# Edges over 128 partitions, and edge scatters and gathers issued from a straight-line program

### What is the reference?

```python
# layer 0: sorted by src, gathers the row of dst
score = a_s[:, src] + a_d[:, dst] + aw_e[:, None] * elem[None, :] + ab[:, None]
w = jnp.exp(-jax.nn.relu(score / 20.0))
pooled = jax.vmap(lambda wi, fi: seg(wi[:, None] * fi))(w, feats[:, dst])
row_sum = jax.vmap(lambda wi: seg(wi))(w)
...
# layer 1: sorted by dst, gathers the row of src, softmax over the edges of a node
alpha = jax.nn.leaky_relu(a_src[src] + a_dst[dst], NEG_SLOPE)
ex = jnp.exp(alpha - amax[dst])
denom = jax.ops.segment_sum(ex, dst, num_segments=N)
```

### What does the change do?

The edges lie in 128 partitions x 391 columns (127 full partitions and 343 edges in the last). The 48 places without an edge get a bin that no bin number equals, and slots behind the sorted records. The staging copies and the hardware loops around the scatters and gathers are gone: each column is sent straight from the records, the indices are cast once by VectorE for the whole stage, and GpSimd's program is unrolled. Scatters no longer wait for earlier ones. In edges 0 GpSimd waits per step of two tiles instead of per four steps; in edges 1 the wait stays one per turn.

```diff
-EC = NE // NP
+EC = -(-NE // P)
+ELAST = NE - (P - 1) * EC
...
-SCATTERS = EC // 16
-SCATTERS_EARLY = 17
+SCATTERS_EARLY = 272
+NOWHERE = 200.0
...
-def scatter_records(nc, pool, to, row, record, stage_row, stage_rec, s_stage, s_scat, begin, end):
-    def scatter(half, i, staged):
-        at = i * 16 + half * 8
-        nc.gpsimd.tensor_copy(stage_row[:, half, :], row[:, bass.ds(at, 8)]).then_inc(s_stage, 1)
-        nc.gpsimd.tensor_copy(stage_rec[:, half], record[:, bass.ds(at, 8), :]).then_inc(s_stage, 1)
-        wait_alone(pool, s_stage, staged + 2 * half + 2)
-        for j in range(8):
-            pool.indirect_dma_start(
-                out=to, out_offset=bass.IndirectOffsetOnAxis(ap=stage_row[:, half, j:j + 1].bitcast(U32), axis=0),
-                in_=stage_rec[:, half, j, :], in_offset=None).then_inc(s_scat[half], 16)
+def scatter_records(pool, to, row, record, s_scat, begin, end):
+    for t in range(begin, end):
+        pool.indirect_dma_start(
+            out=to, out_offset=bass.IndirectOffsetOnAxis(ap=row[:, t:t + 1].bitcast(U32), axis=0),
+            in_=record[:, t, :], in_offset=None).then_inc(s_scat[t % 2], 16)
     for half in range(2):
-        scatter(half, begin, 0)
-    with pool.Fori(1, end - begin) as i:
-        for half in range(2):
-            wait_alone(pool, s_scat[half], i * 128)
-            scatter(half, i + begin, i * 4)
-    for half in range(2):
-        pool.wait_ge(s_scat[half], 128 * (end - begin))
+        pool.wait_ge(s_scat[half], 16 * ((end - half + 1) // 2 - (begin - half + 1) // 2))
...
-        src = m.sb("src", [NP, EC], I32)
+        src = m.sb("src", [P, EC], I32)
...
+            for t in (src, dst, wgt):
+                nc.vector.memset(t[:, ELAST:], -1).then_inc(s_none, 1)
...
-            o.done(nc.vector.tensor_copy(bin_of0[:], rest[:]))
+            o.done(nc.vector.scalar_tensor_tensor(bin_of0[:], whole[:], -NOWHERE, rest[:], ALU.mult, ALU.max))
...
 # edges 0, GpSimd
-            with pool.Fori(1, G0_N // RING) as i:
-                for half in range(2):
-                    wait_alone(pool, s_agg, (i - 1) * RING + (half + 1) * RING // 2)
-                    gather(i, half, i * 2 + half + 1)
+            pool.wait_ge(s_idx, 1)
+            for s in range(G0_N):
+                if s >= RING:
+                    wait_alone(pool, s_agg, s - RING + 1)
+                for j in range(2):
+                    pool.indirect_dma_start(
+                        out=rows[:, s % RING * 2 + j, :], out_offset=None, in_=k["table"],
+                        in_offset=bass.IndirectOffsetOnAxis(ap=rec[:, s * 2 + j, 0:1].bitcast(U32), axis=0)
+                    ).then_inc(s_rows[s % RING], 16)
...
 # edges 1, GpSimd
-            def step(i, j, u):
-                if not known(i) or i >= RING:
+            pool.wait_ge(s_idx, 1)
+            for i in range(TURNS):
+                j = (i - 1) % RING
+                if i >= RING:
                     wait_alone(pool, s_agg, i - RING + 1)
-                nc.gpsimd.tensor_copy(index[:, j, :], rec[:, bass.ds(i * TG, TG), 0:1].rearrange("p a b -> p (a b)")
-                                      ).then_inc(s_idx, 1)
-                wait_alone(pool, s_idx, i + 1)
                 for q in range(TG):
                     pool.indirect_dma_start(
                         out=rows[:, j, q, :], out_offset=None, in_=k["table1"],
-                        in_offset=bass.IndirectOffsetOnAxis(ap=index[:, j, q:q + 1].bitcast(U32), axis=0)
+                        in_offset=bass.IndirectOffsetOnAxis(ap=rec[:, i * TG + q, 0:1].bitcast(U32), axis=0)
                     ).then_inc(s_rows[j], 16)
```

More of the change, by code:

```diff
@@ L104, in rank_count_bins @@
     for j in range(n):
-        o.done(o.eng.tensor_scalar(junk[:, j], bins, iota[0:NP, bass.ds(b + j, 1)], 0.0, ALU.is_equal, ALU.add,
+        o.done(o.eng.tensor_scalar(junk[:, j], bins, iota[0:bins.shape[0], bass.ds(b + j, 1)], 0.0, ALU.is_equal, ALU.add,
                                    accum_out=cnt[:, bass.ds(b + j, 1)]))
@@ L114, in rank_bases @@
     o.settle()
-    o.done(o.eng.tensor_tensor_scan(start, one[0:NP, 0:nbins], groups, 0.0, ALU.mult, ALU.add))
+    o.done(o.eng.tensor_tensor_scan(start, one[0:groups.shape[0], 0:nbins], groups, 0.0, ALU.mult, ALU.add))
     o.settle()
@@ L129, in rank_slots_bins @@
     for j in range(n):
-        o.done(o.eng.tensor_scalar(masks[:, j], bins, iota[0:NP, bass.ds(b + j, 1)], None, ALU.is_equal))
+        o.done(o.eng.tensor_scalar(masks[:, j], bins, iota[0:bins.shape[0], bass.ds(b + j, 1)], None, ALU.is_equal))
     o.settle_alone()
@@ L155, in turn_starts @@
     pe.wait_ge(s_col, 2 * done + 1)
-    nc.tensor.transpose(ps_column[0:nbins, 0:NP], start[0:NP, 0:nbins], ident[0:NP, 0:NP]).then_inc(s_row, 1)
+    n = start.shape[0]
+    nc.tensor.transpose(ps_column[0:nbins, 0:n], start[:, 0:nbins], ident[0:n, 0:n]).then_inc(s_row, 1)
     pe.wait_ge(s_col, 2 * done + 2)
@@ L290, in stage_project0 @@
         assert G0_BINS % RB == 0
-        src = m.sb("src", [NP, EC], I32)
[L293 to L301, removed]
+        src = m.sb("src", [P, EC], I32)
+        dst = m.sb("dst", [P, EC], I32)
+        wgt = m.sb("wgt", [P, EC])
+        key = m.sb("key", [P, EC])
+        whole = m.sb("whole", [P, EC])
+        rest = m.sb("rest", [P, EC])
+        slot = m.sb("slot", [P, EC])
+        mask = m.sb("mask", [P, RB, EC], BF16)
+        running = m.sb("running", [P, RB, EC])
+        ones = m.sb("ones", [P, EC])
         iota_g = m.sb("iota_g", [P, G1_N])
@@ L304, in stage_project0 @@
         column = m.sb("column", [P, 1])
[L306 to L315, removed]
+        bin_of0 = m.sb("bin_of0", [P, EC], BF16)
+        bin_of1 = m.sb("bin_of1", [P, EC], BF16)
+        record0 = m.sb("record0", [P, EC, 4])
+        row0 = m.sb("row0", [P, EC], I32)
+        cnt = m.sb("cnt", [P, P])
+        prefix = m.sb("prefix", [P, P])
+        total = m.sb("total", [P, P])
+        groups = m.sb("groups", [P, P])
+        start = m.sb("start", [P, P])
+        first = m.sb("first", [P, P])
         pad = m.sb("pad", [P, 4 * G0_TILES])
@@ L318, in stage_project0 @@
         zrow = m.sb("zrow", [P, D])
-        stage_row = m.sb("stage_row", [NP, 2, 8], I32)
-        stage_rec = m.sb("stage_rec", [NP, 2, 8, 4])
         st = m.sb("st", [NP, TN, 6])
@@ L365, in stage_project0 @@
         s_const = m.sem("const")
+        s_none = m.sem("no_edges")
         s_x = m.sem("x")
@@ L375, in stage_project0 @@
         s_rows = m.sem("rows_known")
-        s_stage = m.sem("staged")
         s_scat = [m.sem(f"scattered{i}") for i in range(2)]
@@ L412, in _ @@
         def _(sp):
+            sp.wait_ge(s_none, 3)
             for t, s in ((src, a["src"]), (dst, a["dst"]), (wgt, a["edge_weight"])):
-                sp.dma_start(t[:], s.rearrange("(p c) -> p c", p=NP)).then_inc(s_edges, 16)
+                sp.dma_start(t[0:P - 1, :], s[0:(P - 1) * EC].rearrange("(p c) -> p c", p=P - 1)).then_inc(s_edges, 16)
+                sp.dma_start(t[P - 1:P, 0:ELAST], s[(P - 1) * EC:NE].rearrange("(p c) -> p c", p=1)).then_inc(s_edges, 16)
             sp.dma_start(k["x"][:], a["x"].rearrange("(p t) d -> p t d", p=NP)).then_inc(s_x, 16)
@@ L426, in _ @@
             sp.wait_ge(s_pad, 3)
-            sp.dma_start(k["sorted0"].rearrange("(p t) f -> p (t f)", p=P), pad[:]).then_inc(s_fill, 16)
+            sp.dma_start(k["sorted0"][0:P * G0_TILES, :].rearrange("(p t) f -> p (t f)", p=P), pad[:]).then_inc(s_fill, 16)
             sp.dma_start(k["expert_in"].rearrange("(t p) d -> p t d", p=P),
                          spread(zrow[:].unsqueeze(1), P, X_N, D)).then_inc(s_fill, 16)
-            sp.dma_start(k["sorted1"].rearrange("(p t) f -> p (t f)", p=P), pad1[:]).then_inc(s_fill, 16)
+            sp.dma_start(k["sorted1"][0:P * G1_N, :].rearrange("(p t) f -> p (t f)", p=P), pad1[:]).then_inc(s_fill, 16)
             sp.sem_inc(s_tab, 16)
@@ L460, in _ @@
             pool.wait_ge(s_fill, 48)
-            scatter_records(nc, pool, k["sorted0"], row0, record0, stage_row, stage_rec, s_stage, s_scat, 0, SCATTERS)
+            scatter_records(pool, k["sorted0"], row0, record0, s_scat, 0, EC)
         @block.scalar
@@ L533, in _ @@
             o.done(nc.vector.memset(ones[:], 1.0))
-            dve.wait_ge(s_edges, 48)
+            dve.wait_ge(s_edges, 96)
             dve.wait_ge(s_const, 8)
@@ L540, in _ @@
             split_index(o, whole[:], rest[:], key[:], TN)
-            o.done(nc.vector.tensor_copy(bin_of0[:], rest[:]))
+            o.done(nc.vector.scalar_tensor_tensor(bin_of0[:], whole[:], -NOWHERE, rest[:], ALU.mult, ALU.max))
+            o.done(nc.vector.tensor_scalar(slot[:, ELAST:], k["iota"][:, 0:EC - ELAST], float(P), float(P * G0_TILES + P - 1), ALU.mult, ALU.add))
             o.done(nc.vector.tensor_copy(record0[:, :, 0], dst[:]))
@@ L551, in _ @@
             dve.wait_ge(s_base, 1)
-            o.done(nc.vector.tensor_copy(prefix[:, 0:G0_BINS], ps_rank[0:NP, 0, 0:G0_BINS]))
```

(63 more changed lines are left out.)

### Where does the old version spend its time?

One profiled execution on the slowest core, in us unless ns is written; L12 is line 12 of the kernel. 1 busy time (PEld: TensorE's weight loads), 2 busy tenths in 40 slices (PEclk: granted clock), 3 DMA queues, 4 the chain that ended last, 5 costly groups with the idle time before them and its releaser, 6 DMA issues. The chain is left out here.

```text
span 3846.8 us, 54793 instructions
## 1 busy us (share of the span) xinstructions
PE 1901.0 (49%) x12473; PEld 1322.9 (34%) x12474; DVE 1938.2 (50%) x5547; ACT 806.2 (21%) x2540; POOL 2138.9 (56%) x2169
## 2 busy tenths in 40 slices
PE   0784430055555554338881018744555545552397
PEld 0443320044444443325551006432333333331275
DVE  8677970066566566302220173475555555555622
ACT  0341100033333332012220002201222222221122
POOL 1777777666666663277777727606665666660000
PEclk9996665567677676569996558865666566555599
DMA  4110000153233236333331201105322322273100
GB/s 165 17 20 3 2 2 2 17 163 83 82 83 84 79 82 50 115 76 71 74 72 15 70 21 22 16 0 113 78 75 73 77 76 75 74 76 57 51 14 20
DMA packets 178231, 225.58 MB, mean 59 GB/s; under 512 B 86005, under 2 KB 137713, under 8 KB 178056
## 3 DMA queue, kind: packets, MB, share of 16 engines
q0 software_dynamic: 83328, 140.71, 18.9%
q1 hardware_dynamic: 94852, 84.30, 7.7%
HBM read 185.01 MB, written 38.87 MB: 58 GB/s over the span
## 5 line engine op out<-in xcount | busy, mean ns | idle before, releaser
L234 POOL DMA_INDIRECT mid_sorted<-p_stage_rec,p_stage_row x528 | 656.2, 1243 | 201.6 <-issue 143.1
L2084 POOL DMA_INDIRECT e_rows<-mid_table,e_index x488 | 525.2, 1076 | 184.0 <-issue 137.1
L861 POOL DMA_INDIRECT e_rows<-mid_table,e_index x448 | 435.0, 971 | 166.4 <-issue 124.5
L2350 PE MATMUL e_ps_A<-e_rows,e_weight 128*32 128x65 f32 x3904 | 272.0, 293 | 354.7 <-issue 343.4
L234 POOL DMA_INDIRECT mid_sorted<-x_stage_rec,x_stage_row x272 | 323.3, 1189 | 102.3 <-issue 72.5
L1030 PE MATMUL e_ps_A<-e_rows,e_hot 128*125 128x260 f32 x896 | 369.1, 552 | 0.0
L2350 PEld LDWEIGHTS e_ps_A<-e_rows,e_weight 128*32 128x32 f32 x3904 | 166.5, 149 | 459.1 <-issue 459.1
L1015 PE MATMUL e_ps_T<-e_identb,e_hot 128*125 128x128 bf16 x454 | 95.9, 308 | 297.7 <-DVE e_hot L892 235.3
L2304 ACT ACTIVATE e_acc<-e_state 128x66 f32 x488 | 126.0, 258 | 525.1 <-issue 412.8
L1030 PEld LDWEIGHTS e_ps_A<-e_rows,e_hot 128*125 128x125 f32 x896 | 224.1, 277 | 33.9
L2117 DVE TENSOR_REDUCE e_found<-e_ps_S 128x64 f32<-128x192 f32 x61 | 21.8, 358 | 331.7 <-PE e_ps_S L2358 304.6
(11 more groups left out here) (517 smaller groups left out, 4464.6 us busy)
## 6 DMA issues: line engine op xcount, KB each, us to landing
e_rows<-mid_table,e_index POOLq DMA_INDIRECT x936
mid_sorted<-p_stage_rec,p_stage_row POOLq DMA_INDIRECT x528
mid_expert_in<-p_zrow SPq DMA_DIRECT2D x1, 8192.0 KB
w<-in_L_ffn_w SPq DMA_DIRECT2D x16, 512.0 KB
x_w<-in_L_ffn_w SPq DMA_DIRECT2D x16, 512.0 KB
x_xs<-mid_expert_in SPq DMA_DIRECT2D x64, 128.0 KB
x_b<-in_L_ffn_b SPq DMA_DIRECT2D x64, 128.0 KB
mid_expert_out<-x_y SPq DMA_DIRECT2D x64, 128.0 KB
```

The costliest lines, as they stand in the source:

```text
L234: pool.indirect_dma_start(out=to, out_offset=bass.IndirectOffsetOnAxis(ap=stage_row[:, half, j:j + 1].bitcast(U32), axis=0), in_=stage_rec ...
L861: pool.indirect_dma_start(out=rows[:, tile, :], out_offset=None, in_=k["table"], in_offset=bass.IndirectOffsetOnAxis(ap=index[:, half, j:j ...
L2084: pool.indirect_dma_start(out=rows[:, j, q, :], out_offset=None, in_=k["table1"], in_offset=bass.IndirectOffsetOnAxis(ap=index[:, j, q:q + ...
L2350: last = mm(sums_of(j)[h * B1:(h + 1) * B1, q // HALF, at:at + W1], weight[:, q, h * B1:(h + 1) * B1], rows[:, j, q, h * W1:(h + 1) * W1], ...
```

### How fast was the old version?

| what | value |
|---|---|
| time, median of 3 | 3599.06 us (3598.24 to 3601.83) |
| span of the profiled execution | 3846.8 us |
| GpSimd (POOL) busy | 2138.9 us (56%) |
| VectorE (DVE) busy | 1938.2 us (50%) |
| TensorE (PE) busy | 1901.0 us (49%) |
| ScalarE (ACT) busy | 806.2 us (21%) |

### What did the forecast say?

GpSimd was taken to set the end of project 0 and experts and to pace edges 0, with waiting in edges 1. Terms of -172, -68, -90 and -25 us gave -355, scaled to -332: 3270 us, range 3170 to 3380.

### Did it help?

New time over old: 0.9133, so faster.

The changed kernel took 3287.55 us, median of four timed executions (3285.42 to 3291.03), beside 3600.44 us for the kernel before. The ratio is 0.9133, 95% interval 0.9121 to 0.9146: 313 us less.

A forecast was written before the change was run, and what follows sets the result against it.

The forecast's parts named there:

- A scatter over 128 partitions takes 0.96 us instead of 1.19: Scatters in project 0 and experts: with 0.30 us of issue, about 1.26 us each instead of 1.49.
- Project 0 gives 172 us: Project 0: 391 scatters x 1.26 = 493 us, ending near 585 instead of 759, still behind VectorE: -172 us.
- Experts gives 68 us, and its end falls to TensorE: Experts: 272 scatters x 1.26 = 343 us, ending at 2020, so TensorE's end before 2050 counts: -68 us.
- Edges 0 gives 90 us, through the gate per pair: Edges 0: a step of some 3.2 us falls to 2.8 without cast and waiting, 224 x 0.4: -90 us.
- Edges 1 gives 25 us, since GpSimd waits for the sums anyway: Edges 1: GpSimd already waits 138.8 us, the gate stays, the cast's saving mostly becomes waiting: -25 us.
- Scaling the sum by time over span, 3599 / 3847: Whole kernel: the sum of -355 us of profiled span, scaled by 3599 / 3847, becomes -332 us.
- The rival, issue slower by 0.5 us per DMA, at 3860 us: Unrolled program: slower issue costs project 0 105 us, experts 100, edges 0 70; near 3860 us; chance of slower 0.02.

### Why was the prediction right, and where its steps were wrong?

Main cause of the measured outcome: GpSimd's chain of indirect DMAs set the pace of four stages (project 0, experts and both edge stages), and the change shortens that chain in all four. Applied to the kernel before one at a time, the 128-partition layout with the staging kept brought 129.2 us, the scatters unrolled without staging at 125 partitions 75.6, the unrolled gathers of edges 1 67.6 and those of edges 0 38.7. They sum to 311.1 us of the 313 measured. The largest part comes from the length of one scatter, 1.19 us over 125 partitions and 0.96 over 128. The forecast of 3270 us was 18 us under the 3287.55 measured; the direction and that main mechanism were right, but the sizes of its terms were wrong in both directions and partly cancelled, so that the number came as near as it did by luck.

- **A scatter over 128 partitions takes 0.96 us instead of 1.19.** Right. It was read from gathers of both widths in the kernel before; 0.962 us was measured. With 127 partitions, in a kernel that leaves out the edges of the last one, the same scatter took 2.55 us and the kernel 4401.9, so it is not a matter of more or fewer partitions. The Trainium skill, "DMA: Bandwidth & Descriptors", section "Why a DMA increments its semaphore by 16 and not by 1", says that a DMA is spread over the largest number of DMA engines up to 16 that divides the slowest dimension of both its sides; it gives 16 engines for 128 partitions and one for 127. An estimate by that rule for 125 is 5. The trace agrees in its order: 0.96, 1.19 and 2.55 us for 128, 125 and 127. How many engines served one scatter was not read from a trace.
- **Project 0 gives 172 us.** The term was too large. Measured from the start of the program to the first gather of edges 0 this stretch went from 769 us (in the trace with only edges 1 changed, whose stages up to there are those of the kernel before) to 650, which is 119 less. Two costs were missed. First, the scatters began at 106.4 us instead of 87.4, since the edges arrived at 31.1 us and not at 8.9; with the load over 127 partitions cut into 112 and 15 they arrived before 6.2 us and the kernel took 3271.3 us, 16 less. Second, 391 scatters took 530 us and not 493: up to 550 us, while the other engines work, there are 326 of them in the 444 us from their start, 1.36 us each; once the others are idle the step is 1.26. Its sum was also off by itself: scatters from 86 us on that take 493 end at 579, not at 585.
- **Experts gives 68 us, and its end falls to TensorE.** Too small, and the second half was wrong: from the first send of rows to the first gather of combine it went from 519.3 to 433.3 us, 86 less. TensorE is done by 1750 us and the scatters end at 1767, so GpSimd still sets the end. In the trace read for the forecast TensorE worked on until after 2000 us; in the trace with only edges 1 changed, where this stage is that of the kernel before and the span agrees with the time, it was through with all but 8 of its 1152 matrix products 308 us after the scatters of that stage began, and the scatters ran on for about 125 us more.
- **Edges 0 gives 90 us, through the gate per pair.** Wrong: changed alone it gave 38.7. The forecast counted 2 us of waiting before a cast as time that the finer gate would win, though the row names no engine of the core as its releaser. In the trace with only edges 1 changed, which has the old edges 0, the casts of this stage waited 10.0 us in all instead of 113.1. There eight gathers and a cast took 10.74 us; after the change eight gathers take 10.00, and 56 x 0.74 = 41 us is already more than was gained, so nothing is left for the finer gate. The old gate in the unrolled program was not run.
- **Edges 1 gives 25 us, since GpSimd waits for the sums anyway.** Wrong: changed alone it gave 67.6. The 138.8 us of waiting before the casts was 0.1 us in the trace with only the scatters changed, whose edges 1 are those of before and whose span agrees with its time; GpSimd set the pace, 11.5 us a turn before and 10.3 after.
- **Scaling the sum by time over span, 3599 / 3847.** Wrong in kind. The 247 us by which the profiled execution was longer did not lie evenly over it: from the first gather of edges 0 to experts it took 832 us where the trace with only edges 1 changed took 728; the gathers of edges 1 took 866 us from first to last, and 712 in the trace with only edges 0 changed; experts took 519.3 us with and without. Project 0 and experts should not have been scaled at all, and the edge stages could not be read from that trace. Why that execution was longer stays open.
- **The rival, issue slower by 0.5 us per DMA, at 3860 us.** It did not come: between two DMAs of the unrolled program stand 0.30 us, as before. Its price was also added up wrongly. The 105 and 100 us in project 0 and experts come out only if the 0.5 us are put on the old step of 1.49 us; put on the forecast 1.26 they give 15 and 39 us.

The total came out near because 53 us too much in project 0 and 51 in edges 0 stood against 18 and 43 too little in experts and edges 1, and the scaling took off another 23.

### What carries over to other kernels?

Where GpSimd issues one indirect DMA after another and nothing else ends last, count their time as number times (length + 0.30 us of issue), and choose the number of partitions for the length: here 128 was worth 129 us over 125, and 127 cost 1114. While the other engines worked, a scatter and its issue took 1.36 us on average and not 1.26, so such a sum comes out low. The number of partitions matters for a plain load at the head of the critical path too: 16 us here. Before two stages are compared, compare the profiled span with the timed runs: where they differ by 7%, waits in that trace (here 2 us per eight gathers, and 138.8 us on one group) may not exist in the runs that count, and a change that is meant to remove such a wait may find nothing to remove.

### What did the runs show of the hardware that was not expected?

- GpSimd's own time for an indirect DMA of one row per partition depends on the partition count in jumps: 0.96 us at 128, 1.19 at 125, 2.55 at 127. For a scatter and a gather of the same width it is the same to 0.03 us.
- Three loads of 194 KB over 127 partitions landed at 31 us; cut into 112 and 15 partitions they had landed when VectorE was first ready for them at 6 us.
- A scatter over 128 partitions is stretched while VectorE runs some of its instructions. In the kernel after, the timeline of all engines; TensorE and ScalarE are idle in this stretch:

```profile
551.77 3.80 DVE L134 TENSOR_TENSOR_SCAN p_running<-p_ones,p_first,p_mask 128x391 f32<-128x391 f32 x4 [0.17 <-DVE p_mask L131]
552.10 1.47 POOL L230 DMA_INDIRECT mid_sorted<-p_record,p_row  x1 [0.30 <-issue]
553.87 1.54 POOL L230 DMA_INDIRECT mid_sorted<-p_record,p_row  x1 [0.30 <-issue]
555.67 2.69 DVE L137 COPY_PREDICATED p_slot<-p_mask,p_running 128x391 f32<-128x391 uint16 x4
555.72 1.35 POOL L230 DMA_INDIRECT mid_sorted<-p_record,p_row  x1 [0.30 <-issue]
557.37 1.10 POOL L230 DMA_INDIRECT mid_sorted<-p_record,p_row  x1 [0.31 <-issue]
```

During the scan two scatters take 1.47 and 1.54 us, during the predicated copy 1.35 and 1.10; once VectorE is idle, each takes 0.96. Nothing here shows what the two engines share.
